# Homes of buffers in an attention-and-MLP kernel on one core: operands of TensorE at multiples of 128 bytes

**Profiler page.** The page is one execution under the profiler, slowest core; times in us unless marked ns, Lnnn a source line. Parts: engine busy times, 40 slices in busy tenths (PEclk is TensorE's granted clock), DMA queues, the critical chain, the costliest instruction groups (busy, mean ns, idle before and its releaser), DMA issues.

```text
span 1062.9 us, 16682 instructions
## 1 busy us (share of the span) xinstructions
PE 1029.1 (97%) x5668; PEld 806.1 (76%) x5668; DVE 833.5 (78%) x1548; ACT 518.9 (49%) x884; POOL 229.0 (22%) x193
## 2 busy tenths in 40 slices
PE   4998999999999999999999999999999999999995
PEld 2766778877887777557788888888888888888884
DVE  4746787888788868859978878978878788788787
ACT  3544452616262625465556465365464554653532
POOL 0000110400130012315521231321312313213222
PEclk9999999999999999999999999999999999999998
DMA  9514312412230215344401021030120210200202
GB/s 346 222 57 140 109 41 70 140 60 100 80 130 21 100 65 182 107 168 154 146 1 40 1 90 41 1 129 2 46 85 1 89 40 1 90 1 1 90 1 79
DMA packets 29609, 86.80 MB, mean 82 GB/s; under 512 B 5204, under 2 KB 6612, under 8 KB 24152
## 3 DMA queue, kind: packets, MB, share of 16 engines
q1 hardware_dynamic: 26264, 70.38, 19.7%
q10 hardware_dynamic: 2256, 8.09, 2.0%
q0 software_dynamic: 1008, 7.34, 1.6%
HBM read 63.17 MB, written 22.63 MB: 81 GB/s over the span
## 4 chain that ended last, share of the span: by engine, by line
PE 92%; DVE 4%; DMA 2%; issue 1%; SPq 0%; DVEq 0%; ACT 0%; ACTq 0%
PE bank L114 81%; PE bank L1247 3%; PE bank L1915 1%; PE bank L1085 1%; PE bank L1074 1%; DMA wmod_sb<-in_wmod 1%; PE bank L1095 1%; DVE acc L1850 1%; DMA down_scale<-in_down_scales 1%; PE bank L1286 1%; PE bank L1175 1%; PE bank L1062 1%; PE bank L1296 0%; DVE h_lo L723 0%; PE bank L1225 0%
## 5 line engine op out<-in xcount | busy, mean ns | idle before, releaser
L1850 DVE SCALAR_TENSOR_TENSOR acc<-bank,scale,acc 128x512 f32<-128x512 f32 x528 | 368.6, 744 | 93.0 <-PE bank L114 93.0
L114 PE MATMUL bank<-h_hi,gu_w 128*128 128x512 f32 x704 | 281.6, 400 | 1.2 <-DVE acc L1850 1.2
L114 PE MATMUL bank<-h_lo,gu_w 128*128 128x512 f32 x704 | 276.9, 393 | 0.0
L114 PE MATMUL bank<-down_w,hid_hi 128*128 128x512 f32 x704 | 217.6, 390 | 0.2
L1617 POOL TENSOR_TENSOR hid_lo<-gate,hid_hi 128x512 fp32r<-128x512 f32 x87 | 112.7, 1296 | 389.6 <-ACT hid_hi L1687 389.6
L1716 ACT ACTIVATE acc<-bank,scale 128x512 f32<-128x512 f32 x176 | 119.2, 683 | 118.7 <-PE bank L114 118.6
L114 PEld LDWEIGHTS bank<-h_hi,gu_w 128*128 128x128 f32 x704 | 132.0, 187 | 35.8 <-DVE acc L1850 5.2
L114 PEld LDWEIGHTS bank<-down_w,hid_hi 128*128 128x128 f32 x704 | 131.6, 188 | 31.6 <-issue 2.2
L114 PEld LDWEIGHTS bank<-h_lo,gu_w 128*128 128x128 f32 x704 | 132.2, 188 | 30.7 <-issue 0.2
L114 PE MATMUL bank<-down_w,hid_lo 128*128 128x512 f32 x352 | 139.2, 395 | 0.0
L1687 ACT ACTIVATE hid_hi<-gate 128x512 fp32r<-128x512 f32 x87 | 55.1, 633 | 153.3 <-DVE gate L1833 150.1
(11 more groups left out here) (194 smaller groups left out, 1601.0 us busy)
## 6 DMA issues: line engine op xcount, KB each, us to landing
x_in<-x_after_attention SPq DMA_DIRECT2D x8, 1028.0 KB, 4.8
x_in<-in_x SPq DMA_DIRECT2D x8, 1024.0 KB, 5.2
x_res<-x_after_attention SPq DMA_DIRECT2D x7, 1028.0 KB, 6.3
x<-in_x SPq DMA_DIRECT2D x7, 1024.0 KB, 5.7
out<-o_sb POOLq DMA_DIRECT2D x7, 1024.0 KB, 8.9
words<-in_gu_down_words SPq DMA_DIRECT2D x22, 256.0 KB, 2.6
gate_up_values<-words SPq DMA_DIRECT2D x22, 256.0 KB, 2.1
gu_w<-gate_up_values SPq DMA_DIRECT2D x11, 512.0 KB, 7.9
```

The source lines that it names most:

```text
L114: last = nc.tensor.matmul(out, stationary, moving, start=start_first and i == 0, stop=stop_last and i == len(parts) - 1)
L1850: nc.vector.scalar_tensor_tensor(acc[s][u][:], part[(2 * g + u) % 4][:], scale[:, u, f, g:g + 1], acc[s][u][:], ALU.mult, ALU.add).then_in ...
```

**Starting point.**

| | before |
|---|---|
| median of 3 executions | 1065.38 us (1063.25 to 1066.74) |
| the profiled execution: its own time, its span | 1064.56 us, 1062.9 us |
| granted TensorE clock, mean | 0.994 |
| TensorE matmul busy | 1029.1 us, 97% |
| VectorE, ScalarE, GpSimd busy | 78%, 49%, 22% |
| gate-up matmuls (`gu_w` stationary) | 704 with `h_hi`, 704 with `h_lo` |
| down matmuls (`hid` stationary) | 704 with `hid_hi`, 352 with `hid_lo` |
| K, V and Q matmuls | 9 groups of 128 |
| output product (`m`, `qn`) | 3 groups of 96 |
| idle of VectorE at line 1850, waiting for TensorE | 93.0 us |
| idle of TensorE waiting for VectorE at line 1850 | 1.2 us |

**Computes.**

```python
# x: (4, 1024, 512) float32, D_MODEL 512, 16 heads of 32, inner width I = 1408
def attn(x, wq, bq, wk, bk, wv, bv, wo, bo):
    Q, K, V = heads(x @ wq.T + bq), heads(x @ wk.T + bk), heads(x @ wv.T + bv)
    Q, K = elu(Q) + 1.0, elu(K) + 1.0
    KV = einsum('bhsd,bhse->bhde', K, V)
    out = einsum('bhsd,bhde->bhse', Q, KV) / (einsum('bhsd,bhd->bhs', Q, K.sum(-2))[..., None] + 1e-8)
    return merge_heads(out) @ wo.T + bo

def ffn(x, gate_up_packed, gate_up_scales, down_packed, down_scales):
    w_gu, w_down = dequant_fp4(...), dequant_fp4(...)   # one scale for 128 inputs
    gate, up = split(x @ w_gu.T)
    y = (silu(gate) * up) @ w_down.T
    return y / sqrt(mean(y * y) + 1e-6)

mod = (silu(c) @ wmod).reshape(4, 6, 1, 512)
sa, ca, ga, sb, cb, gb = mod[:, 0], ..., mod[:, 5]
ga, gb = (sign_of(g) * maximum(abs(g), 0.25) for g in (ga, gb))
x = x + ga * attn(layernorm(x) * (1 + ca) + sa, ...)
x = x + gb * ffn(layernorm(x) * (1 + cb) + sb, ...)
```

**Modification.** Fillers are put in or resized so that the tensors that TensorE reads begin at multiples of 128 bytes in their partition, and `c_sb` and `silu_c` move to the end of the opening's memory. No instruction is added, removed or put in another order.

```diff
--- before.py
+++ after.py
@@ -40,6 +40,7 @@
 NIB = 8
 WPG = P // NIB
 XW = D + 2
+X_GAP = 32
 LN_EPS = 1e-5
 RMS_EPS = 1e-6
 DEN_EPS = 1e-8
@@ -137,6 +138,7 @@
         table_row = ctx.enter_context(nc.sbuf_tensor("table_row", [P, 1], F32))
         mod_first = ctx.enter_context(nc.sbuf_tensor("mod_now_b", [P, 4 * KC], F32))
         shift_sb = ctx.enter_context(nc.sbuf_tensor("shift_sb", [P, 8], I32))
+        ctx.enter_context(nc.sbuf_tensor("line_gap", [P, 8], F32))
 
 
         with ExitStack() as attention_memory:
@@ -205,12 +207,13 @@
     weights = {n: (sb(f"{n}_hi", [P, KC, D], F32R), sb(f"{n}_lo", [P, KC, D], F32R)) for n in ("wk", "wv", "wq")}
     wq, wk, wv = weights["wq"], weights["wk"], weights["wv"]
     x_in = [sb("x_in0", [P, TT, D])]
-    sb("x_in_gap", [P, TT * XW - TT * D])
+    sb("x_in_gap", [P, X_GAP])
     x_in.append(sb("x_in1", [P, TT, D]))
     h_full = [sb(f"h_full{i}", [P, TOK]) for i in range(2)]
     k_in = sb("k_in", [P, D])
     k_sb = [sb(f"k_sb{i}", [P, D]) for i in range(3)]
     v_sb = [sb(f"v_sb{i}", [P, HEADS, VW]) for i in range(3)]
+    sb("v_gap", [P, 16])
     words = [sb(f"words{i}", [P, D], I32) for i in range(2)]
     h_hi, h_lo = sb("h_hi", [P, KC, TOK], F32R), sb("h_lo", [P, KC, TOK], F32R)
     q_exp = [sb(f"q_exp{i}", [P, TOK]) for i in range(2)]
@@ -223,8 +226,6 @@
     bq_neg = sb("bq_neg", [P, KC])
     pair = sb("pair", [P, 2 * TT, 2])
     mod_now = sb("mod_now", [P, 4 * KC])
-    c_sb = sb("c_sb", [P, KC, BATCH])
-    silu_c = sb("silu_c", [P, KC, QUAD])
     mod_cols = sb("mod_cols_sb", [P, BATCH, 4 * KC])
     stats = sb("stats", [P, 2 * TT, 6])
     moments = sb("moments", [P, 3, 2 * TT])
@@ -249,6 +250,8 @@
 
         mod_rows = [start_sb("mod_rows0", [P, 2 * D])[:], rows_on(raw[1])]
         gate_rows, gate_raw, rows_sign = (rows[0:BATCH, :] for rows in (rows_on(raw[2]), mod_rows[1], mod_rows[0]))
+        c_sb = start_sb("c_sb", [P, KC, BATCH])
+        silu_c = start_sb("silu_c", [P, KC, QUAD])
     q_sb = [sb(f"q_sb{j}", [P, KC, TOK]) for j in range(JB)]
     with ExitStack() as last_memory:
         x2_last = last_memory.enter_context(nc.sbuf_tensor("x2_last", [P, TT, XW], F32))
@@ -1409,6 +1412,7 @@
     rms = sb("rms", [P, TT])
     sb("weights_gap", [P, (12 - FC) * GU - D - 5 * 8])
     x_in = sb("x2_in", [P, TT, XW])
+    sb("x2_in_gap", [P, X_GAP - (TT * XW - TT * D)])
     xn = sb("xn", [P, TT, D])
     h_full = [sb(f"h2_full{i}", [P, TOK]) for i in range(2)]
     h0 = (sb("h2_hi0", [P, KC, TOK], F32R), sb("h2_lo0", [P, KC, TOK], F32R))
```

**Predicted.** The prediction took TensorE's matmul-to-matmul distance to bound the kernel: 8.4 us plus 7.5 us saved, less 0.5 us for waits that become visible, turns 1065.4 us into 1050 us, with a range of 1046 to 1059 us.

**Effect.** The edit hardly moved the run time (+0.23%).

| | before | after |
|---|---|---|
| median, side by side on one chip (11 executions each) | 1064.86 us | 1067.02 us (1065.65 to 1069.62) |
| ratio | | 1.0023, 95% interval 1.0013 to 1.0032 |
| the profiled execution: its own time, its span | 1064.56 us, 1062.9 us | 1066.80 us, 1065.1 us |
| granted TensorE clock, mean | 0.994 | 0.994 |
| idle of VectorE at the sums, waiting for TensorE | 93.0 us | 96.3 us |

The kernel became 0.2% slower, by some 2.2 us, and the interval of the ratio excludes 1. In the profiled executions the loss lies in the MLP, which takes 3.6 us more; up to its start the execution after is 1.4 us ahead.

The account below looks back on a forecast made before the run.

Parts of the forecast that it names:

- What bounds the kernel: Nearly everywhere TensorE: 92% of the chain of waits is its own work; VectorE waited 93.0 us for it.
- A stationary operand off the multiple of 128 costs about 6 ns a matmul, whatever the moving one does: In gate-up, K, V and Q matmuls: a stationary operand off multiples of 128 bytes costs about 6 ns each.
- The sum, 8.4 us from the MLP and 7.5 us from K, V and Q: 1408 gate-up matmuls at 6 ns plus 1152 of K, V and Q at 6.5 ns, together 15.9 us saved on TensorE.
- the 1.6% that it wrote: In the MLP: VectorE, at 78%, has room for an MLP that runs 1.6% faster.
- The rival for "no change": Something else, such as neighbours' traffic, sets the matmul distance in those stages; time stays at 1065 us; within 0.3%: chance 0.08.
- The rival for "slower": Shifted buffers land worse, VectorE's 744 ns sums lengthen by a quarter and limit the MLP; near 1075 us; chance 0.02.

**Why the prediction was wrong.**

The forecast was 1050 us, 15 us faster, in a range of 1046 to 1059; the kernel became 2.2 us slower (ratio 1.0023, interval 1.0013 to 1.0032).

**The main cause of the outcome.** A buffer's home is the byte at which it begins in its partition. The change moved the MLP's tokens, `hid` and `down_w` by 128 bytes and `gu_w` by 32, and so gave them another difference in their remainders by 256 bytes, without closing it: `gu_w` stood 224 bytes past a multiple of 256 and its partners on one, and now `gu_w` stands on one and its partners 128 past. A round of seven matmuls (four of gate-up, three of down) went from 1613 to 1627 ns in the median and the MLP from 597.8 to 601.4 us. With the attention's homes as changed and those of the MLP as before, the kernel took 1062.98 us, so the MLP's half of the change costs 4.0 us and the attention's half brings 1.9. Closing the difference gives about what was forecast of the MLP: with the changed `gu_w` and its partners at a multiple of 256 the round was 1587 ns and the kernel took 1056.72 us.

**What bounds the kernel: right.** TensorE's pace is the time. VectorE waited 93.0 us for it before and 96.3 after; where the round fell to 1587 ns, the MLP fell by 7.3 us, and VectorE still had 85.5 us of waiting for TensorE left.

**"A stationary operand off the multiple of 128 costs about 6 ns a matmul, whatever the moving one does": wrong, and the step that failed.** The quick matmuls of before (the output product at 227 ns, the down product) had two things in common: both operands on a multiple of 128, and both with the same remainder by 256. The forecast took the first; the second decides, and it has to hold for all operands of the matmuls that follow each other. With `gu_w`, tokens, `hid` and `down_w` all 96 bytes past a multiple of 128 the round was 1587 ns and the kernel took 1057.01 us; with all on a multiple of 128, but 128 bytes apart by 256, it is 1627 ns. Rows that contrast two stages can't tell such readings apart, since the stages differ in both. Counted by 256 and not by 128, the homes would have shown that no stage of before had aligned operands with different remainders, and that is just what the change built.

**The sum, 8.4 us from the MLP and 7.5 us from K, V and Q: the size was about right for a repair that this change did not make.** With agreeing remainders the MLP gave 7.3 us (597.8 to 590.5); the forecast's 8.4 us are 1.4% of the MLP, not the 1.6% that it wrote. For K, V and Q, the kernel with every one of these remainders at 128 took 1054.39 us, against 1057.01 and 1056.72 us with only the MLP's agreeing: 2 to 3 us more, from four executions of each kernel, whose times do not overlap (at most 1055.34 us against at least 1055.52). Their mean step fell by 4.4 ns (K, V) and 3.4 ns (Q), which on 1152 matmuls would be 4 to 5 us, and the medians show 2 to 3. In the change itself the mean step of K and V went from 233.2 to 232.6 ns.

**The rival for "no change" (the distance is set by something else, such as the neighbours' traffic): half right.** The remainders set it, and not traffic. The round is back at 1613 ns when the remainders are, and in the kernel before the K and V steps take 233.4 ns with VectorE, ScalarE and GpSimd idle and 233.3 with VectorE busy throughout.

**The rival for "slower" (VectorE's sums lengthen by a quarter): wrong.** They took 745 ns after 744.

**Open.** Why differing remainders cost time, and how much for which difference. It doesn't add up by pairs: K and V, with every load 128 bytes apart by 256 from the operand streamed beside it, pay 6 ns a matmul, while in a kernel where only the crossings between gate-up and down products differ, two in seven loads, a round pays 41 ns. Which two reads have to agree is open too. It is not only the two operands of one matmul, since those agreed in that kernel. The load and the stream that are read at the same time account for each step of the kernel before, but not for the changed kernel, where two steps in which they agree rose from 227 and 226 to 232 and 231 ns. The 1.9 us that the attention's half brought were not traced to a line. A single trace doesn't show them: in kernels with the very same attention the MLP starts anywhere from 462.0 to 465.0 us, and the 1.4 us by which the changed kernel is ahead there lie within that spread.

**What to carry to other kernels.**

In a kernel whose TensorE runs matmul after matmul, compare the starts of successive matmuls stage by stage: 227 against 233 ns here was worth 0.7 to 1% of the kernel, with nothing but fillers. Give the stationary and the moving operands of all matmuls that follow each other the same remainder by 256 bytes; which one it is did not matter among the three tried (0, 128 and 224). A filler moves all that is declared behind it, so after each one list the homes again, and in pairs: aligning each tensor by itself to a smaller unit can make a pair worse.

**What the runs showed of the hardware.**

The pace of 128x128x512 float32r matmuls at the full granted clock depends on the homes of the operands relative to each other: 226.7 ns a matmul (1587 by 7) with equal remainders by 256 bytes, 230 to 233 ns (1613 to 1630 by 7) without. The Trainium skill, "TensorE: Matmul & The Clock Gate", section "Step-by-step: what each phase is for", says that TensorE has two independent read ports and that loading the next weights takes nothing from the running matmul's reads. The trace agrees that the load runs beside the matmul (both start at 702.42 us above), but the pace does depend on how the operands stand to each other: moving `hid` and `down_w`, with what lies between them, by 128 bytes against `gu_w` and the tokens took the round from 1587 to 1628 ns. Whether the load and the stream are what disturb each other is not shown. The same page's section "Back-to-back issue gap" gives 512 / 2.4 + 2.5, about 216 ns, for an isolated matmul of 512 columns; no run here got below 226.7 ns a matmul in a steady round.

The paces are also sharply locked: in an undisturbed stretch a round takes 1613 or 1614 ns each time in the kernel before, 1626 or 1627 after, 1586 or 1587 with equal remainders. Two other cases are not: with 224 against 128 most rounds take 1613 to 1631 ns, and where only the crossings differ 1620 to 1633.
